# Centring moved into the q, k, v weight; causal mask and row selectors as small tiles for two score banks

## The diff under test

Three things change in the attention. First, x isn't normalised before the q, k, v product: x comes a second time from the host, turned (`x_t`), the mean over the rows of the weight is subtracted from the weight once, and the scale of the normalisation is applied where the product is copied out. The tiles `xn` and `xnT` go, and with them `t_x`, `e_x`, `x_out` and `norm1`. Second, the causal mask: a seventh extra row of the stack blanks the scores of late keys for early queries, and the two diagonal blocks are masked by 64 x 64 triangles, two at a time in opposite quarters of the array, in two banks. Third, the selectors take 32 rows each instead of 128, for two banks in turn. The order of the operations before the first step changes with it.

```diff
-AUG = 6
+AUG = 7
+            def load_turned(n, seqs):
+                sp.dma_start(xT[:, :, seqs, :].rearrange("p k b t -> p k (b t)"),
+                             x_t[:, seqs.start * P:seqs.stop * P].rearrange("(k p) n -> p k n", p=P)).then_inc(sem(f"xT_in{n}"), 16)
+            sp.dma_start(wqkv_s[:, :, :], wqkv.rearrange("(k p) n -> p k n", p=P)).then_inc(sem("wqkv_in"), 16)
             sp.dma_start(xs[:, 0, :], x[0, :, :]).then_inc(sem("x_in0"), 16)
+            load_turned(0, slice(0, 2))
...
-            def t_x(b):
...
+            def weight_means():
+                pe.wait_ge(sem("mean_c_ready"), 1)
+                pe.wait_ge(sem("wqkv_in"), 16)
+                for k in range(CK):
+                    last = mm(ring[:, 0, 0:QKVW], mean_c[:, :], wqkv_s[:, k, :], start=(k == 0), stop=(k == CK - 1))
+                last.then_inc(sem("wmean_ps"), 1)
...
-                    last = mm(qkv_bank(b)[:, 0:QKVW], xnT[:, u, k, :], wqkv_s[:, k, :], start=(k == 0), stop=(k == CK - 1))
+                    last = mm(qkv_bank(b)[:, 0:QKVW], xT[:, k, b, :], wqkv_s[:, k, :], start=(k == 0), stop=(k == CK - 1))
...
+            def block_masks(r, weights, moving):
+                for turn in range(2):
+                    for n in range(2):
+                        side = slice(n * HP, n * HP + HP)
+                        bank = ring[side, 2 * r + (turn + n) % 2, :].rearrange("p (i k) -> p i k", i=GRP)
+                        last = mm(bank[:, :, side], weights[side, side],
+                                  moving[side, side].rearrange("p (o k) -> p o k", o=1).broadcast_to([HP, GRP, HP]),
+                                  start=False, stop=True, tile_position=(n * HP, n * HP), skip_group_check=True)
+                return last
...
                 for j in range(2):
                     g = 2 * r + j
-                    bank = ring[:, g, :]
-                    mm(bank, ident_bf[:, :], repeat(mask_bf), start=True, stop=False)
                     for i in range(GRP):
-                        last = mm(bank[:, i * P:(i + 1) * P], qT(b)[0:STK, g * GRP + i, :], kT(b)[0:STK, g, :],
-                                  start=False, stop=(i == GRP - 1))
+                        mm(ring[:, g, i * P:(i + 1) * P], qT(b)[0:STK, g * GRP + i, :], kT(b)[0:STK, g, :],
+                           start=(i == 0), stop=(i == GRP - 1))
+                last = block_masks(r, ident_bf, mask_bf)
...
-                    bank = ring[:, g, :]
-                    mm(bank, mask_bf[:, :], repeat(ident_bf), start=True, stop=False)
-                    mm(bank, kT(b)[0:STK, g, :], qT(b)[0:STK, g * GRP:(g + 1) * GRP, :], start=False, stop=False)
-                    for i in range(GRP):
-                        last = mm(bank[:, i * P:(i + 1) * P], sel_bf[:, j * GRP + i, :], nmT[:, u, r, :],
-                                  start=False, stop=(i == GRP - 1))
+                    mm(ring[:, g, :], kT(b)[0:STK, g, :], qT(b)[0:STK, g * GRP:(g + 1) * GRP, :], start=True, stop=True)
+                block_masks(r, mask_bf, ident_bf)
+                for i in range(GRP):
+                    for j in range(2):
+                        rows = slice(j * NMR, j * NMR + NMR)
+                        last = mm(ring[:, 2 * r + j, i * P:(i + 1) * P], sel_bf[rows, j * GRP + i, :], nmT[rows, u, r, :],
+                                  start=False, stop=True, tile_position=(j * NMR, 0), skip_group_check=True)
...
+                act.wait_ge(sem("rs1_ready"), stats_group(b) + 1)
+                nc.scalar.activation(raw[:, u, :], qkv_bank(b)[:, 0:QKVW], ACT.Copy, scale=rs1[:, b:b + 1])\
...
-            def norm1(b):
...
+            def centre_weights():
+                wait("wmean_ps", 1)
+                tt(wqkv_s[:, :, :], wqkv_s[:, :, :],
+                   ring[:, 0, 0:QKVW].rearrange("p (o n) -> p o n", o=1).broadcast_to([P, CK, QKVW]), ALU.subtract)\
+                    .then_inc(sem("wqkv_ready"), 1)
...
             rope(3)
+            stats1_of(4, 5, 6, 7)
+            moments1(3)
             lows(2)
             for s in range(1, B):
                 maxima(s, 0)
...
-                at_step(norm1, s + 5)
```

More of the change, by code:

```diff
@@ L41 @@
 PARTS = 6
-AUG = 6
+NMR = 32
+HP = P // 2
+AUG = 7
 STK = PARTS * HD + AUG
@@ L79, in stats_group, with decoder_layer @@
     return [n for n, seqs in enumerate(STATS_GROUPS) if seqs.start <= b < seqs.stop][0]
-def decoder_layer(nc, x, ctx_t, skip, filt, wqkv, wo, w1t, w2t, w3t, table, out):
+def decoder_layer(nc, x, x_t, ctx_t, skip, filt, wqkv, wo, w1t, w2t, w3t, table, out):
     with ExitStack() as stack:
@@ L109, in decoder_layer @@
         rs1 = sb("rs1", [P, B])
-        xn = sb("xn", [P, 2, C])
-        xnT = sb("xnT", [P, 2, CK, P])
+        mean_c = sb("mean_c", [P, P])
         raw = sb("raw", [P, 2, QKVW])
@@ L190, in decoder_layer @@
         wabs = hhi[:, :, :, :].rearrange("p u k t -> p (u k t)")
+        xT = kv[:, :, :, :, :].rearrange("p s m j i -> p (s m j i)").rearrange("p (k b t) -> p k b t", k=CK, b=B)
         ident = tab[:, T_ID:T_ID + P]
@@ L239, in _ @@
         def _(sp):
+            def load_turned(n, seqs):
+                sp.dma_start(xT[:, :, seqs, :].rearrange("p k b t -> p k (b t)"),
+                             x_t[:, seqs.start * P:seqs.stop * P].rearrange("(k p) n -> p k n", p=P)).then_inc(sem(f"xT_in{n}"), 16)
+            sp.dma_start(wqkv_s[:, :, :], wqkv.rearrange("(k p) n -> p k n", p=P)).then_inc(sem("wqkv_in"), 16)
             sp.dma_start(xs[:, 0, :], x[0, :, :]).then_inc(sem("x_in0"), 16)
-            sp.dma_start(wqkv_s[:, :, :], wqkv.rearrange("(k p) n -> p k n", p=P)).then_inc(sem("wqkv_in"), 16)
+            load_turned(0, slice(0, 2))
             sp.dma_start(xs[:, 1, :], x[1, :, :]).then_inc(sem("x_in1"), 16)
+            load_turned(1, slice(2, 4))
             sp.dma_start(xs[:, 2:4, :], x[2:4, :, :].rearrange("b p c -> p b c")).then_inc(sem("x_in2"), 16)
+            load_turned(2, slice(4, B))
             sp.dma_start(xs[:, 4:B, :], x[4:B, :, :].rearrange("b p c -> p b c")).then_inc(sem("x_in3"), 16)
@@ L277, in _ @@
             mm, tr = nc.tensor.matmul, nc.tensor.transpose
-            def t_x(b):
[L280 to L285, removed]
+            def weight_means():
+                pe.wait_ge(sem("mean_c_ready"), 1)
+                pe.wait_ge(sem("wqkv_in"), 16)
                 for k in range(CK):
-                    last = tr(qkv_bank(b)[:, k * P:(k + 1) * P], xn[:, u, k * P:(k + 1) * P], ident)
-                last.then_inc(sem("xnT_ps"), 1)
+                    last = mm(ring[:, 0, 0:QKVW], mean_c[:, :], wqkv_s[:, k, :], start=(k == 0), stop=(k == CK - 1))
+                last.then_inc(sem("wmean_ps"), 1)
             owner = []
@@ L299, in qkv @@
             def qkv(b):
-                u = b % 2
-                pe.wait_ge(sem("xnT_ready"), b + 1)
+                if b in (0, 2, 4):
+                    pe.wait_ge(sem(f"xT_in{b // 2}"), 16)
                 if b == 0:
-                    pe.wait_ge(sem("wqkv_in"), 16)
+                    pe.wait_ge(sem("wqkv_ready"), 1)
+                if b >= 5:
+                    pe.wait_ge(sem("raw_ready"), b)
+                elif b >= 2:
+                    pe.wait_ge(sem("raw_ready"), b - 1)
                 for k in range(CK):
-                    last = mm(qkv_bank(b)[:, 0:QKVW], xnT[:, u, k, :], wqkv_s[:, k, :], start=(k == 0), stop=(k == CK - 1))
+                    last = mm(qkv_bank(b)[:, 0:QKVW], xT[:, k, b, :], wqkv_s[:, k, :], start=(k == 0), stop=(k == CK - 1))
                 last.then_inc(sem("qkv_ps"), 1)
@@ L439, in _ @@
             keep_warm(ring[:, 0, :], 12)
+            weight_means()
+            qkv(0)
+            qkv(1)
             pe.wait_ge(sem("table_in"), 16)
[L442 to L446, removed]
             qkv(2)
-            t_x(3)
+            qkv(3)
             t_q(0, 0)
@@ L453, in _ @@
             scores(0, 1)
-            qkv(3)
             t_m(0, 0)
@@ L458, in _ @@
             t_k(1)
-            t_x(4)
             t_q(1, 1)
@@ L473, in _ @@
                 at_step(t_v, s - 3)
-                at_step(t_x, s + 4)
             t_m(B - 1, 1)
@@ L629, in _ @@
             act.dma_start(tab[:, :], table).then_inc(sem("table_in"), 16)
[L631 to L636, removed]
             def e_qkv(b):
@@ L643, in e_qkv @@
                     act.wait_ge(sem("vaug_ready"), b - 1)
-                copy(raw[:, u, :], qkv_bank(b)[:, 0:QKVW]).then_inc(sem("raw_ready"), 1)
+                act.wait_ge(sem("rs1_ready"), stats_group(b) + 1)
+                nc.scalar.activation(raw[:, u, :], qkv_bank(b)[:, 0:QKVW], ACT.Copy, scale=rs1[:, b:b + 1])\
+                    .then_inc(sem("raw_ready"), 1)
             def hi_parts(b):
@@ L720, in _ @@
             copy(sel_bf[:, :, :], over(tab[:, T_SEL:T_SEL + HH], P)).then_inc(sem("consts_ready"), 1)
-            e_x(0)
             e_qkv(0)
-            e_x(1)
+            e_qkv(1)
             hi_parts(0)
-            e_qkv(1)
```

(50 more changed lines are left out.)

## The program it belongs to

```python
def _layernorm(x, axis=-1, eps=1e-05):
    m = jnp.mean(x, axis=axis, keepdims=True); v = jnp.var(x, axis=axis, keepdims=True)
    return (x - m) / jnp.sqrt(v + eps)
# attention: 16 query heads, 4 key/value heads, head size 16, T = 128
q, k, v = split_heads(x @ Wq), split_heads(x @ Wk), split_heads(x @ Wv)
q, k = rope(q), rope(k)
scores = einsum('bhqd,bhkd->bhqk', q, k) / 4 + slopes * min(k_pos - q_pos, 0)
scores = where(k_pos > q_pos, -inf, scores)
out = softmax(scores) @ v @ Wo
...
x = x + attention(_layernorm(x))
x = x + long_convolution_with_gates(_layernorm(x), filt, skip, ctx)
x = x + quantised_gated_ffn(_layernorm(x), w1, w2, w3)
```

## Baseline

| | before |
|---|---|
| median of 3 runs | 221.32 us |
| the profiled execution's own time, its span | 219.77 us, 217.6 us |
| mean granted TensorE clock | 0.984 of full speed |
| busy: TensorE matmul, weight load | 191.3 us (88%), 126.8 us (58%) |
| busy: VectorE, ScalarE, GpSimd | 172.2 us (79%), 108.3 us (50%), 102.8 us (47%) |
| read from HBM, written | 10.68 MB, 1.05 MB |

### Profiler output for the unedited kernel

How to read it: one execution, slowest core, us unless ns; L and a number is a source line. 1 busy time by engine, 2 the same in 40 slices (tenths; PEclk the granted TensorE clock), 3 DMA queues, 4 the chain that set the end, 5 groups by cost and what they waited for, 6 DMA issues and landing times.

```text
span 217.6 us, 3670 instructions
## 1 busy us (share of the span) xinstructions
PE 191.3 (88%) x1214; PEld 126.8 (58%) x1214; DVE 172.2 (79%) x352; ACT 108.3 (50%) x214; POOL 102.8 (47%) x175
## 2 busy tenths in 40 slices
PE   7668599999999999899499999958877899999974
PEld 2235455655665565568388888733525557666653
DVE  1778876688898767889849989998998899777680
ACT  3455567856856434421019900305154788565742
POOL 4353504406352226468699999940314615430420
PEclk9999969999999999999969999999999999999999
DMA  6999045391551600012203322300000000000002
GB/s 203 295 414 350 31 76 107 59 123 28 97 98 22 123 2 0 3 48 74 72 25 98 111 81 73 100 2 0 0 0 3 0 24 24 27 24 0 27 1 71
DMA packets 25377, 15.89 MB, mean 73 GB/s; under 512 B 16400, under 2 KB 24208, under 8 KB 25360
## 3 DMA queue, kind: packets, MB, share of 16 engines
q1 hardware_dynamic: 25216, 15.14, 26.0%
q10 hardware_dynamic: 144, 0.52, 0.9%
HBM read 10.68 MB, written 1.05 MB: 54 GB/s over the span
## 4 chain that ended last, share of the span: by engine, by line
PE 54%; DVE 31%; issue 6%; ACT 3%; POOL 3%; DMA 2%; DVEq 0%; POOLq 0%
PE ring L429 5%; PE ring L430 5%; PE ring L431 5%; PE ring L556 4%; PE pq_pproj L305 4%; PE pacc L380 4%; PE pacc L408 3%; DVE kv L1143 3%; DVE ham L1104 3%; PE ring L346 3%; PE ring L344 3%; DVE nmax L926 3%; PE ring L364 3%; PE ring L367 3%; DVE z L984 3%
## 5 line engine op out<-in xcount | busy, mean ns | idle before, releaser
L1265 POOL TENSOR_TENSOR kv<-vT,cT 128x512 f32<-128x512 f32 x32 | 34.2, 1071 | 0.0
L1342 POOL TENSOR_TENSOR hv<-pT,hrc 128x1024 f32<-128x1024 f32 x7 | 13.3, 1904 | 39.1 <-DVE htop L1124 39.1
L429 PE MATMUL ring<-kv,toep 128*128 128x256 f32 x64 | 20.3, 400 | 5.3 <-issue 2.8
L984 DVE TENSOR_TENSOR z<-ring,cT 128x512 f32<-128x512 f32 x32 | 21.8, 681 | 4.0 <-PE ring L431 3.8
L926 DVE TENSOR_REDUCE nmax<-ring 128x8 f32<-128x1024 f32 x16 | 19.6, 1223 | 4.3 <-PE ring L346 3.9
L986 DVE TENSOR_REDUCE oT<-z 128x64 f32<-128x512 f32 x32 | 22.0, 686 | 1.1
L430 PE MATMUL ring<-kv,toep 128*128 128x256 f32 x64 | 19.8, 393 | 0.0
L431 PE MATMUL ring<-kv,toep 128*128 128x256 f32 x64 | 19.5, 387 | 0.0
L695 ACT ACTIVATE pT<-ring 128x1024 f32<-128x1024 f32 x16 | 16.4, 1026 | 3.5 <-PE ring L367 3.5
L1117 DVE SCALAR_TENSOR_TENSOR pT<-ring,sw,pT 128x1024 f32<-128x1024 f32 x8 | 10.2, 1279 | 7.8 <-PE ring L556 6.5
L429 PEld LDWEIGHTS ring<-kv,toep 128*128 128x128 f32 x64 | 10.6, 193 | 9.9 <-issue 8.3
(11 more groups left out here) (185 smaller groups left out, 496.8 us busy)
## 6 DMA issues: line engine op xcount, KB each, us to landing
toep<-filt SPq DMA_DIRECT2D x32, 128.0 KB, 2.0
cT<-ctx_t SPq DMA_DIRECT2D x2, 512.0 KB, 8.5
w1f<-w1t SPq DMA_DIRECT2D x1, 1024.0 KB, 11.0
w2f<-w2t SPq DMA_DIRECT2D x1, 1024.0 KB, 13.1
w3f<-w3t SPq DMA_DIRECT2D x1, 1024.0 KB, 15.0
out<-res SPq DMA_DIRECT2D x8, 128.0 KB, 1.7
tab<-table ACTq DMA_DIRECT2D x1, 512.0 KB, 4.2
xs<-x SPq DMA_DIRECT2D x1, 512.0 KB, 6.4
```

What stands on the lines that cost most here:

```text
L429: mm(ring[:, slot, C:2 * C], toep[:, t % U, P:C], kvs[:, 0, :], start=True, stop=False)
L984: tt(zt, y, ci, ALU.mult).then_inc(sem("z_ready"), 1)
L1265: Q.tensor_tensor(kv[:, t % NSLOT, :, :, :], vi, cj, ALU.mult).then_inc(sem("kv_ready"), 1)
L1342: Q.tensor_tensor(split(hv[:, u, :], NF), split(hid[:, u, :], NF), over(hrc[:, u, :], QG), ALU.mult)\
```

## Measured

Slower: a run takes 2.0% more time than it did.

The kernel after takes 224.88 us (median of 4 runs, 223.24 to 226.45) against 221.34 us before (4 runs beside them): ratio 1.0198, 95% interval 1.014 to 1.0255. It is slower by 2%, where 4% faster was forecast.

What follows compares the result with a forecast made beforehand. TensorE was taken to bound the attention steps and VectorE the stretch before them. Gains of 6.3 us over seven steps and 2.7 us before them summed to 9 us, giving 212.3 us, range 207.5 to 217.5.

Steps and rivals of the forecast that it cites:

- the tiles: Attention steps: smaller masks and selectors overlapping in the array were counted at 0.9 us for each of seven steps, 6.3 us.
- the start: Before the first step: normalisations and two copies go, late statistics and weight centring come in; 2.7 us gain counted.
- The masks and the selectors halve: Each attention step on TensorE: masks 0.88 us less, selectors 0.44 us less, up to 1.3 us in all.
- The values matmuls: Evidence for tile overlap: 8 instructions of 512 columns take 1.06 us, a quarter of the projection's time per column.
- Late steps wait for VectorE's normalised values: Late attention steps: TensorE already waits 0.32 us there, so selector and mask gains ahead of that wait are lost.
- Before the first step VectorE is the tightest: Ahead of the attention steps: VectorE is busy 11.77 of 13.40 us, so removing its work gains 2.7 us.
- The forecast way to a slower kernel: Small tiles don't overlap and some 256 show 98 ns weight loads: about 240 us; chance of any slower result 0.05.

## Looking back

### Why the prediction was wrong

The main cause of the slower kernel is the granted clock. The new order ahead of the first attention step leaves TensorE idle for 4.83 us, and a little later for 2.01 us, and in both the clock falls from 2.4 to 1.2 GHz, for 23 us together instead of 3.8 us before the change. With blank matmuls put into the idle time, and everything else as in the change, the kernel took 219.48 us and the ratio to the kernel before went from 1.0198 to 0.9988: 2.1 points, 4.6 of 221 us, with intervals that allow some 1.4 to 2.8. A part of that is clock that the kernel before didn't have either (its mean was 0.984 beside this run, that of the filled kernel 0.993). Runs at equal clock part the two: the kernel before took 218.89 us at 0.991 to 0.992, the filled one 219.54 us at 0.992, 0.3% more. So by estimate some 1.7 of the 2.0% are the clock's, and 0.3% are what the later start, and the blanks themselves, cost beyond the gain in the steps.

The page of the Trainium skill "TensorE: Matmul & The Clock Gate", section "What's actually happening", says that half rate is the default and that activity releases it. The trace agrees in where the clock falls: inside the two waits, and nowhere in these stretches once they were filled. It doesn't follow for every wait: with the centring alone one of 2.19 us brought no fall.

The profiled executions add up, by when the values (softmax times v) of the first and of the last sequence start, before the change and after it:

```profile
35.06 1.07 PE L380 MATMUL pacc<-pT,vaug 128*32 128x512 f32 x8
...
95.11 1.07 PE L380 MATMUL pacc<-pT,vaug 128*32 128x512 f32 x8 [0.34 <-issue]
```

```profile
42.21 1.93 PE L400 MATMUL pacc<-pT,vaug 128*32 128x512 f32 x8
...
101.11 1.06 PE L400 MATMUL pacc<-pT,vaug 128*32 128x512 f32 x8 [0.35 <-issue]
```

With the waits filled they start at 37.21 and 95.11 us. So in the change the clock costs 5.0 us up to the first values and 1.0 us in the first step behind them (9.83 instead of 8.81 us); the later start costs 2.15 us, or up to 1.9 us more if the kernel before had kept its clock in its 3.8 us at half; and the seven steps at full clock give 2.15 us back (57.90 instead of 60.05 us). With the small tiles alone the same seven steps took 58.32 us, and with the centring alone the first three, in which the input turns had stood, took 26.28 instead of 26.92 us. Behind the attention the change lost a further 1.0 us in this execution, with a fall at about 151 us where the one before had one at about 110 us. It was the slowest of its four, so its 7.0 us of span are more than the medians' 3.5 us.

The forecast of 212.3 us missed by 12.6 us: 4.6 us for the clock, which it left out; 4.7 us for the tiles (6.3 counted, 1.6 measured); and 4.9 us for the start (2.7 counted as gain, 2.15 lost). These come from different runs and make 1.6 us more than the miss.

Point by point:

- *The masks and the selectors halve: 1.3 us of TensorE's time a step, 0.9 us at the end.* The mechanism was right and its size wrong by a factor of three or more. Pairs do run together: eight selectors span 0.39 us, as four did before, and two mask passes of 256 columns span 0.30 us and four 0.41 us, so that a second pair adds 0.11 us, the time of one pass. But on every change between the 128 x 128, 64 x 64 and 32-row shapes TensorE stood for about 0.1 us. In a group of turned scores the two score products (0.44 us together), the four mask passes (0.21 us) and the eight selectors (0.22 us) make 0.87 us, and 1.20 us were measured, with three changes in it: from the first score product to the masks 0.53 us, to the selectors 0.34 us, to the projection 0.33 us. That group went from 1.32 to 1.20 us, a group of scores for the row maximum stayed at 0.88 us with its two changes, and the late steps went from 8.16 to 7.88 us. With the tiles alone the kernel was faster by 0.7%, 1.6 us, where 6.3 us were counted for the steps. The Trainium skill, "TensorEngine Tiling (Array Packing)", section "Key Properties", says: "Mode switching requires drain". The trace agrees that TensorE stands at each change, for about 0.1 us. Whether that is the drain isn't shown: the first weight load of a new shape, 0.10 us long, starts only with its matmul (both at 74.41 us), where before the change it ran 0.11 us ahead (66.82 and 66.93 us), so it may be that load in the open. The values matmuls, which the prediction took as evidence, are 1 us of work of one shape; here there is 0.2 us between two changes.
- *Late steps wait for VectorE's normalised values, and the gain ahead of that wait is lost.* Right: the wait grew from 0.32 to 0.40 us.
- *Before the first step VectorE is the tightest; taking work off it gives 2.7 us.* This step failed. It read a busy share of 88% as the limit, where a chain through all engines was. The q, k, v product starts no earlier (8.37 us, 8.09 before): loading the weight first, the means of its rows (1.53 us) and the centring (0.95 us) take the place of the normalisation, its turn and its copy. Then GpSimd's reciprocal root for sequences 2 and 3 stands ahead of the first sine terms, as it did before, but the statistics that it waits for now come behind the first cosines on VectorE: the sine terms start at 12.87 us instead of 10.74 us, and the first turn of q at 18.60 us instead of 16.20 us. The statistics of the last four sequences, moved ahead of the first step's row maximum, put 1.9 us on that maximum's way (1.40 for the four, 0.36 and 0.17 us for what follows them). With the centring alone, and this order, the kernel took 223.06 us, 1.4% more than before. With the root behind the sine terms, the late statistics put back and the rest of the change kept, it took 220.10 us, ratio 0.9943 (0.9877 to 1.0009), at a mean clock of 0.960; its run at 0.983 took 216.94 us, where the kernel before took 219.1 to 219.9 us at 0.984. The sine terms and the first turn of q before the change:

```profile
10.74 1.20 POOL L1234 TENSOR_TENSOR rot_b<-raw,tab 128x160 f32<-128x160 f32 x2
...
16.20 0.62 PE L319 MATMUL pq_pproj<-ident_bf,qk 128*102 128x128 bf16 x8 [1.43 <-DVE qk L909]
```

- *The clock was left out of the sum: this step failed too, by 4.6 us.* The page before showed it at full speed but for two slices, and the prediction took its durations as fixed. Before, q, k, v products and input turns stood between the links of the first sequence's chain; the change pulls the products together and takes the turns away, which leaves the hole.
- *The forecast way to a slower kernel*, tiles that don't overlap with weight loads in the open, at 240 us, isn't what happened; by its own numbers (some 256 loads of 98 ns, 25 us) it would have been about 246 us.

The parts don't add: with the centring alone 1.4% were lost and with the tiles alone 0.7% gained, which would make 0.7% lost, and 2.0% were. The mean granted clock goes the same way: 0.981 for the kernel before beside these two, 0.975 and 0.976 with either part, 0.942 with both. Why the clock stays low for so much longer with both isn't shown by any run.

### What to carry to other kernels

Work taken off an engine that isn't the end of the chain gives idle time, not speed; on TensorE that idle time can cost the clock, and while it is down a matmul takes twice as long (2.90 instead of 1.45 us here). So look first at what filled the waits of a start-up chain, and keep something there. Count a small tile by its pass and by the change of shape on either side of it (about 0.1 us here), and group work of one shape before counting on overlap. Where an engine's order is fixed by the program, a small instruction with a late input, such as a root of a few values, stops everything that stands behind it. And where the granted clock differs from run to run, compare runs of equal clock before saying what a change is worth.

### What the hardware showed that was not expected

The clock came back late. After the fall in the 4.8 us wait it stayed at half for 13.4 us, though TensorE was busy for 11.0 of them, and after the 2.0 us wait for 10.1 us, with TensorE busy for 9.3; with the four late statistics alone put back it stayed for 19 us after one fall. In the profiled executions with full-size masks it lasted 3.8 us (before) and 3.7 us (centring alone). With the tiles alone, in the old order, it was 10 us. One execution of each is too little to lay this on the tiles: the kernel before varied by itself between 0.969 and 0.992 of mean clock from run to run, and its time with it, from 222.8 to 218.6 us.
